# A transformer layer with routed experts on eight cores: the shared expert's second layer ahead of the routed blocks, and a fourth weight lane

## What was changed

The shared second layer and the biases' product with the gates run before block 0 and are added to x in SBUF there; the gates are transposed in the last half of the shared first layer; sw2 and the biases are loaded before that. fmB, which holds the shared hidden values (now in the order of the tokens), is then free and holds the fourth lane of W13 and W2; lanes are 12 blocks long instead of 16. The first layers are cast into DRAM whole, so a block's first layer is one gather and no longer two. In the tail only the gathered y is added. The casts of the last experts stand behind the load of sw2.

```diff
-LANES = 3
-LANE_BLOCKS = 16
+LANES = 4
+LANE_BLOCKS = 12
...
-    W13 = [warena[:, 8192:16384], fmA[:, 0:8192], warena[:, 0:8192]]
-    W2 = [warena[:, 16384:20480], fmA[:, 8192:12288], fmA[:, 12288:16384]]
-    SW2 = warena[:, 0:8192]
+    W13 = [fmA[:, 0:8192], warena[:, 0:8192], warena[:, 8192:16384], fmB[:, 0:8192]]
+    W2 = [fmA[:, 8192:12288], warena[:, 16384:20480], fmA[:, 12288:16384], fmB[:, 8192:12288]]
+    SW2 = warena[:, 8192:16384]
...
+    def hs(fcg, t0, t1):
+        at = t0 // 512 * 4096 + fcg * 512 + t0 % 512
+        return fmB[:, at: at + t1 - t0]
...
         def cast_ahead(x):
-            for c0 in range(0, AHEAD, AHEAD // AHEAD_DMAS):
+            for c0 in range(0, 8192, 8192 // CAST_DMAS):
...
+        e.wait_ge(*pe.of("sh3", 0, 3, 3))
+        e.dma_start(out=pieces(SW2), in_=pieces(W["sw2"])).then_inc(landed("sw2"), 16)
+        for x in range(14, NE):
             cast_ahead(x)
...
         def gather_hidden(s):
             b, lane = block_of(s), s % LANES
-            e.indirect_dma_start(out=W13[lane][:, 0:AHEAD], out_offset=None, in_=w13_bf,
-                                 in_offset=bass.IndirectOffsetOnAxis(ap=widx[:, b:b + 1], axis=0),
-                                 bounds_check=lim, oob_is_err=False).then_inc(landed(f"w13_{lane}"), 16)
-            e.indirect_dma_start(out=W13[lane][:, AHEAD:8192], out_offset=None, in_=W["w13b"],
+            e.indirect_dma_start(out=W13[lane], out_offset=None, in_=w13_bf,
                                  in_offset=bass.IndirectOffsetOnAxis(ap=widx[:, b:b + 1], axis=0),
                                  bounds_check=lim, oob_is_err=False).then_inc(landed(f"w13_{lane}"), 16)
...
         e.wait_ge(*dve.of("widx"))
-        e.wait_ge(landed("ahead"), 16 * AHEAD_DMAS * NE)
-        e.wait_ge(*pe.of("sh3", 0, 3, 3))
+        gather_output(1)
+        e.wait_ge(landed("ahead"), 16 * CAST_DMAS * NE)
+        e.wait_ge(*pe.of("sh3", 1, 1, 3))
         gather_hidden(0)
-        gather_output(0)
...
+        e.wait_ge(*pe.of("sh3", 1, 2, 3))
+        gather_output(0)
+        e.wait_ge(*pe.of("sh3", 1, 3, 3))
         gather_hidden(1)
...
+        gather_output(2)
+        e.wait_ge(*pe.of("sy", NTT - 1))
         gather_hidden(2)
-        gather_output(2)
+        gather_hidden(3)
+        gather_output(3)
...
-            if s == NBLK - 3:
-                e.wait_ge(*pe.of("bh", s, 1))
-                e.dma_start(out=pieces(SW2), in_=pieces(W["sw2"])).then_inc(landed("sw2"), 16)
...
+        for ts in range(NTT):
+            pc, pd = sybanks(ts)
+            e.wait_ge(*dve.of("shm", 19 + ts // 4 * 4))
+            if ts >= 2:
+                e.wait_ge(*dve.of("sye1", ts - 2))
+            if ts == 1:
+                e.wait_ge(*dve.of("shm", 30))
+            gT = gateT[0:17, ts * 128:(ts + 1) * 128]
+            group2(pc[:, :], pd[:, :],
+                   [hs(fcg, ts * 128, (ts + 1) * 128) for fcg in range(8)],
+                   [SW2[:, fcg * 1024: fcg * 1024 + 512] for fcg in range(8)],
+                   [SW2[:, fcg * 1024 + 512:(fcg + 1) * 1024] for fcg in range(8)],
+                   pre_c=[(gT, b2all[0:17, 0:512])], pre_d=[(gT, b2all[0:17, 512:1024])]
+                   ).then_inc(*pe.tick("sy", ts))
+            if ts == 11:
+                block_transpose(0)
+
         e.wait_ge(*dve.of("shm", 31))
-        e.wait_ge(*dve.of("bo3"))
         for s in range(NBLK + 1):
...
-        for ts in range(NTT + 1):
-            if ts < NTT:
-                shared_out(ts)
-            if ts >= 1:
-                experts_out(ts - 1)
+        for ts in range(NTT):
+            experts_out(ts)
```

More of the change, by code:

```diff
@@ L21 @@
 FDFF = 1024
-AHEAD, AHEAD_DMAS = 7168, 4
+CAST_DMAS = 4
 RFF_SCALE = math.sqrt(2.0 / 64.0) * math.sqrt(math.exp(-0.5))
@@ L55 @@
     "wv": [128, 8192], "woT": [128, 8192],
-    "w13a": [NE * 128, AHEAD], "w13b": [NE * 128, 8192 - AHEAD], "w2": [NE * 128, 4096],
+    "w13": [NE * 128, 8192], "w2": [NE * 128, 4096],
     "sw13": [2, 128, 8192], "sw2": [128, 8192],
 }
-LANES = 3
-LANE_BLOCKS = 16
+LANES = 4
+LANE_BLOCKS = 12
 NBLK = (2 * N - NE) // 128 + NE
@@ L119, in program @@
     W = {k: nc.dram_tensor(k, shp, F32, kind="ExternalInput").ap() for k, shp in WEIGHT_SHAPES.items()}
-    w13_bf = nc.dram_tensor("w13_bf", [NE * 128, AHEAD], BF16, kind="Internal").ap()
+    w13_bf = nc.dram_tensor("w13_bf", [NE * 128, 8192], BF16, kind="Internal").ap()
     ln2_dr = nc.dram_tensor("ln2_dr", [N, D], BF16, kind="Internal").ap()
@@ L220, in program @@
     ssil = [hbuf[:, 4096:5120].bitcast(F32), pPT[:, 0:1024].bitcast(F32)]
-    gateT = [xg[3], xg[0]]
-    b2all = xg[1]
+    gateT = hbuf[0:32, 0:2048]
+    b2all = pPT[:, 1024:2048]
     brow0 = pPT[0:1, 0:1024]
@@ L272, in ybanks, with sybanks @@
         return (psC, psD) if ts % 2 == 0 else (psF, psH)
+    def sybanks(ts):
+        return (psC, psF) if ts % 2 == 0 else (psG, psB)
+    def hs(fcg, t0, t1):
+        at = t0 // 512 * 4096 + fcg * 512 + t0 % 512
+        return fmB[:, at: at + t1 - t0]
     wv_nat, wo_t = warena[:, 0:8192], warena[:, 8192:16384]
@@ L399, in cast_ahead @@
         def cast_ahead(x):
-            for c0 in range(0, AHEAD, AHEAD // AHEAD_DMAS):
-                c1 = c0 + AHEAD // AHEAD_DMAS
-                e.dma_start(out=w13_bf[x * 128:(x + 1) * 128, c0:c1], in_=W["w13a"][x * 128:(x + 1) * 128, c0:c1]
+            for c0 in range(0, 8192, 8192 // CAST_DMAS):
+                c1 = c0 + 8192 // CAST_DMAS
+                e.dma_start(out=w13_bf[x * 128:(x + 1) * 128, c0:c1], in_=W["w13"][x * 128:(x + 1) * 128, c0:c1]
                             ).then_inc(landed("ahead"), 16)
@@ L408, in cast_shared @@
                         ).then_inc(landed(f"sw13_{half}"), 16)
-        for x in range(0, 11):
+        for x in range(0, 10):
             cast_ahead(x)
@@ L413, in gpsimd_program @@
         cast_shared(0)
-        for x in range(11, 13):
+        for x in range(10, 12):
             cast_ahead(x)
@@ L417, in gpsimd_program @@
         cast_shared(1)
-        for x in range(13, NE):
+        for x in range(12, 14):
+            cast_ahead(x)
+        for i in range(7):
+            e.wait_ge(landed(f"ln2s{i}"), LN2_STORES[i])
+        e.dma_start(out=b2all[0:16, :], in_=W["L0_ffn_b2"]).then_inc(landed("b2"), 16)
+        e.dma_start(out=b2all[16:17, :], in_=W["L0_ffn_sb2"][None, :]).then_inc(landed("b2"), 16)
+        e.wait_ge(*pe.of("sh3", 0, 3, 3))
+        e.dma_start(out=pieces(SW2), in_=pieces(W["sw2"])).then_inc(landed("sw2"), 16)
+        for x in range(14, NE):
             cast_ahead(x)
@@ L443, in gather_output @@
                                  bounds_check=lim, oob_is_err=False).then_inc(landed(f"w2_{lane}"), 16)
-        for i in range(7):
-            e.wait_ge(landed(f"ln2s{i}"), LN2_STORES[i])
         e.memset(xg[0], 0.0).then_inc(*pool.tick("xz", 0))
@@ L463, in gpsimd_program @@
         gather_x(3)
-        e.wait_ge(*pe.of("sh3", 1, 1, 3))
+        e.wait_ge(*pe.of("sh3", 1, 2, 3))
+        gather_output(0)
+        e.wait_ge(*pe.of("sh3", 1, 3, 3))
         gather_hidden(1)
-        e.wait_ge(*pe.of("sh3", 1, 2, 3))
-        gather_output(1)
-        e.wait_ge(*pe.of("sh3", 1, 3, 3))
+        gather_output(2)
+        e.wait_ge(*pe.of("sy", NTT - 1))
         gather_hidden(2)
-        gather_output(2)
+        gather_hidden(3)
+        gather_output(3)
         e.wait_ge(*pe.of("btr", 0))
@@ L482, in gpsimd_program @@
                 gather_output(s - 1 + LANES)
-            if s == NBLK - 3:
-                e.wait_ge(*pe.of("bh", s, 1))
-                e.dma_start(out=pieces(SW2), in_=pieces(W["sw2"])).then_inc(landed("sw2"), 16)
-        e.wait_ge(*pe.of("btr", NBLK - 1))
-        e.dma_start(out=b2all[0:16, :], in_=W["L0_ffn_b2"]).then_inc(landed("b2"), 16)
-        e.dma_start(out=b2all[16:17, :], in_=W["L0_ffn_sb2"][None, :]).then_inc(landed("b2"), 16)
         for i in range(NY):
@@ L749, in tensor_program, with turn_gates @@
             attend(qi)
+        def turn_gates(b4):
+            if b4 == 0:
+                e.wait_ge(*dve.of("gw"))
+                e.wait_ge(*dve.of("idf"))
+                e.wait_ge(*act.of("lnev", 2, NTT - 1))
+            else:
+                e.wait_ge(*act.of("gtev", b4 - 1))
+            transposes([psE_f[0:16, i * 128:(i + 1) * 128] for i in range(4)],
+                       [gatew[:, (b4 * 4 + i) * 16:(b4 * 4 + i + 1) * 16] for i in range(4)],
+                       idf).then_inc(*pe.tick("gtr", b4))
         for half in range(2):
@@ L802, in tensor_program @@
                         m.then_inc(*pe.tick("bsel"))
+                    if 24 <= j < 28:
+                        turn_gates(j - 24)
         def block_transpose(s):
@@ L815, in block_hidden @@
             if w == 0:
-                e.wait_ge(landed(f"w13_{s % LANES}"), 32 * (s // LANES + 1))
+                e.wait_ge(landed(f"w13_{s % LANES}"), 16 * (s // LANES + 1))
                 e.wait_ge(*act.of("xtev", s))
```

(33 more changed lines are left out.)

## What the kernel has to compute

```python
x = x + attention(layernorm(x))            # per core: [2048, 1024]
xf = layernorm(x)
logits = xf @ gate_w.T                     # 16 experts, two are taken for each token
gatew = one_hot(top2(logits)) * normalised sigmoid scores      # [2048, 16]
y = 0
for e in range(16):                        # routed experts, DFF = 512
    h = silu(xf @ w1[e].T + b1[e]) * (xf @ w3[e].T + b3[e])
    y = y + gatew[:, e:e+1] * (h @ w2[e].T + b2[e])
hs = silu(xf @ sw1.T + sb1) * (xf @ sw3.T + sb3)               # shared expert, 1024 wide
y = y + hs @ sw2.T + sb2
x = x + y
```

## The kernel as it stood

| | us |
|---|---|
| median of 3 runs (range) | 913.7 (878.53 to 933.96) |
| the profiled execution | 877.19 |
| its span, slowest of 8 cores (fastest) | 875.4 (836.8) |
| TensorE busy | 720.5 (82%) |
| VectorE busy | 393.0 (45%) |
| DMA queue of GpSimd, share of 16 engines | 73.4% |
| bytes moved by the core's DMA | 163.92 MB |

### Profiler output for the unedited kernel

How to read it: one execution, slowest core, us unless ns; L and a number is a source line. 1 busy time by engine, 2 the same in 40 slices (tenths; PEclk the granted TensorE clock), 3 DMA queues, 4 the chain that set the end, 5 groups by cost and what they waited for, 6 DMA issues and landing times.

```text
span 875.4 us, 16699 instructions; the slowest of 8 cores (836.8 to 875.4 us)
## 1 busy us (share of the span) xinstructions
PE 720.5 (82%) x6036; PEld 424.1 (48%) x6036; DVE 393.0 (45%) x762; ACT 247.9 (28%) x508; POOL 266.9 (30%) x304
## 2 busy tenths in 40 slices
PE   1467899999799999898887598659889879878983
PEld 1233333334445444444775476547667667653331
DVE  5865734437655476321232133213332333344877
ACT  2567413354442421112232122112222222220000
POOL 0570000000010300042454255435554555314540
PEclk9879999999999999999899899889999999999997
DMA  8999999999979999988669998992792797977997
GB/s 261 261 154 107 110 117 110 105 111 122 145 109 171 140 135 116 110 210 204 155 213 252 209 248 211 266 193 89 234 240 86 222 254 242 231 170 261 304 305 306
DMA packets 54127, 163.92 MB, mean 187 GB/s; under 512 B 19817, under 2 KB 19945, under 8 KB 49440
## 3 DMA queue, kind: packets, MB, share of 16 engines
q0 software_dynamic: 39136, 115.45, 73.4%
q1 hardware_dynamic: 10368, 33.25, 10.5%
q10 hardware_dynamic: 4544, 14.16, 4.4%
HBM read 328.50 MB, written 66.58 MB: 451 GB/s over the span
## 4 chain that ended last, share of the span: by engine, by line
PE 56%; DMA 20%; issue 9%; DVE 8%; POOL 3%; ACT 3%; another core or an unknown queue 0%; DVEq 0%; SPq 0%; ACTq 0%; POOLq 0%
PE psA L539 8%; PE psB L539 7%; DMA warena<-w,hbuf 6%; DMA fmA<-y_dr,hbuf 5%; PE psG L539 4%; DMA fmA<-w,hbuf 4%; DMA warena<-w13b,hbuf 3%; PE psC L551 3%; PE psH L539 3%; PE psD L539 3%; PE psD L552 3%; PE psE L558 3%; PE psF L689 2%; PE psF L551 2%; DMA biasf<-biases 2%
## 5 line engine op out<-in xcount | busy, mean ns | idle before, releaser
L539 PE MATMUL psB<-hbuf,warena 128*128 128x128 bf16 x992 | 64.9, 223 | 13.0 <-issue 7.9
L407 POOL DMA_DIRECT2D warena<-sw x2 | 1.1, 548 | 223.7 <-PE psE L558 223.7
L539 PEld LDWEIGHTS psB<-hbuf,warena 128*128 128x128 bf16 x992 | 59.5, 100 | 19.3 <-issue 17.0
L426 POOL DMA_INDIRECT stage<-ln_dr,hbuf x24 | 24.1, 1006 | 108.8 <-DVE hbuf L1435 58.7
L499 POOL DMA_INDIRECT fmA<-y_dr,hbuf x32 | 33.7, 1053 | 54.9 <-DVE xres L1473 22.5
L1045 ACT COPY hbuf<-psE 128x1024 bf16<-128x1024 bf16 x47 | 48.3, 1027 | 2.2 <-PE psE L558 1.8
L539 PE MATMUL psA<-hbuf,warena 128*128 128x128 bf16 x512 | 35.3, 234 | 13.7 <-DMA warena<-w13b,hbuf 12.2
L558 PE MATMUL psE<-idbf,stage 128*128 128x128 bf16 x304 | 27.1, 235 | 22.8 <-DVE stage L1124 20.9
L1458 DVE SCALAR_TENSOR_TENSOR hbuf<-psB,hbuf 128x128 bf16<-128x128 f32 x32 | 9.8, 347 | 78.2 <-PE psB L539 55.3
L432 POOL DMA_INDIRECT warena<-w_bf,hbuf x31 | 30.6, 988 | 44.6 <-PE psB L539 13.4
L539 PEld LDWEIGHTS psA<-hbuf,warena 128*128 128x128 bf16 x512 | 33.8, 106 | 18.6 <-issue 16.2
(11 more groups left out here) (386 smaller groups left out, 1763.8 us busy)
## 6 DMA issues: line engine op xcount, KB each, us to landing
w_bf<-w13a POOLq DMA_DIRECT2D x64, 448.0 KB, 77.8
y_dr<-hbuf SPq DMA_DIRECT2D x16, 512.0 KB
y_dr<-pPT SPq DMA_DIRECT2D x16, 512.0 KB
out<-xres ACTq DMA_DIRECT2D x16, 512.0 KB, 9.4
y_dr<-scr SPq DMA_DIRECT2D x15, 512.0 KB
warena<-sw POOLq DMA_DIRECT2D x3, 2048.0 KB, 16.9
xres<-x_in SPq DMA_DIRECT2D x4, 1024.0 KB, 25.3
xres<-x_in ACTq DMA_DIRECT2D x3, 1024.0 KB, 18.8
```

The source lines that it names most:

```text
L426: e.indirect_dma_start(out=xg[s % NX], out_offset=None, in_=ln2_dr, in_offset=bass.IndirectOffsetOnAxis(ap=gidx[:, b:b + 1], axis=0), boun ...
L539: m = e.matmul(ps, l, r, start=first and i == 0, stop=final and i == n - 1)
```

## Timing with the edit

Run time went up by 3.1%.

The changed kernel takes 906.44 us (median of 4 runs, 904.92 to 912.18). Its ratio to the kernel before, from runs made side by side, is 1.0309 (95% interval 1.0224 to 1.0393): about 3% slower.

What follows compares the result with a forecast made beforehand. It took the loop to stay near its DMA work, with clustered loads holding blocks up, and the tail to be held by gathers and stores. 875 + 64 (front) - 43 (loop) - 3 (tail) = 893 us, range 876 to 912.

Steps and rivals of the forecast that it cites:

- 64 us in front: Ahead of block 0: the shared second layer (62 us), gates' transposes and start add 64 us, nothing else on the path.
- The tail gives back little: Tail after the last block: gathers and stores start no earlier, DMA engines 88% busy, so 90 us become about 87.
- The strongest way to the other side: Whole kernel: four lanes hide every load, loop 312 us, tail 70, end at 857; faster by over 2% had chance 0.07.
- The loop, 43 us shorter: Routed loop: fourth lane, no w13b gather and no sw2 load shrink it by some 43 us, to 332.
- An estimated 270 us: DMA busy time in the routed loop: 300 us before, 270 after, with clustered loads still holding blocks up.
- Undisturbed, 6.6 us a block, 312 us for the loop: TensorE in the routed loop: 80 matmuls a block, 47 blocks and last output layer; about 63 of 375 us are stalls.
- The larger casts should delay nothing: Casts ahead of the loop: 14% more columns end later, but under the shared second layer, so no delay.

Runs made afterwards that it cites:

- the bare tail: The kernel before with the shared second layer's 288 matmuls and 32 additions left out of the tail, loads and transposes kept: ratio 1.0037.

## Review

### Why the prediction was right on two stages and short on the loop and the sum

The main cause of the 3.1% is the move of the shared second layer from the tail to the front of the routed loop. It stood beside a tail that the DMA engines bound, where it cost nothing: left out there, the kernel took 1.0037 (0.9996 to 1.0078) of its time. In front of the loop it takes 67 us of TensorE's time. Made alone, with three lanes and the old casts, the move cost 6.4% (1.0641, interval 1.0565 to 1.0718), 56 us, with the DMA engines 51% busy beside it on core 5. Whole casts under it gave back 21 us (to 1.0399) and the fourth lane perhaps 8 more (to 1.0309).

**64 us in front: right.** The forecast was 64 us between the shared first layer and block 0. Measured, it is 67 us on the core that was slowest before.

**"The tail gives back little", 90 to 87 us: right.** That core's tail takes 90 us, and the slowest core's 86. The strongest way to the other side was a tail of 70 us once VectorE is free of the shared additions. Those additions and their matmuls left out by themselves gave nothing: on core 1 the tail took 88 us, and VectorE waited 42.3 us for gathered y in place of 11.3.

**The loop, 43 us shorter: this is the step that failed.** The kernel's time is that of the core that ends last. That is core 5, and its loop went from 360 to 340 us, 20 us shorter. The sum was made on core 1 and handed on as the kernel's time. There the number came out, 376 to 330 us, but not by the mechanism: the fourth lane (a fourth buffer for an expert's weights) and the gathers left out were to take away waits for loads, and those waits were 31.5 us before and 33.6 after. What went was idle time of TensorE for which the profile names no releaser, 33.0 to 5.8 us, then 9 us behind ScalarE and VectorE, and 12 us of busy time. That the number was met there is luck. Of the 11 us between the forecast's 893 and the profiled span of 904, 6 are the difference between the two cores, and 5 stand already on core 1 (898), where front, tail and loop were each off by 3 us or less.

**"An estimated 270 us" of DMA work in the loop: the term under that step, mis-sized.** Measured it is 330 x 0.89 = 294 us on core 1 and 340 x 0.92 = 313 us on core 5, where it was 302 in the kernel before. The gather of the columns cast on the way and the load of sw2 did leave the loop, but four lanes of 12 blocks can load an expert more often than three of 16: 9.43 MB more on core 5, three loads of 3.15 MB, with the lanes as the only difference, and its loop was 335 us with three lanes and 340 with four. On the two cores where the fourth lane spares a load the loop fell by 38 and 32 us, on the other core with three loads more it grew by 7.

**"Undisturbed, 6.6 us a block, 312 us for the loop": wrong as a floor.** On core 1 the stretch that gave the pace held idle time without a releaser. At full pace the changed kernel's chain on core 5 shows 5.75 us a block, 270 us for 47, and core 2 ran its loop in 303 us. So against that pace core 1's loop lost some 105 us and not 63, and it still loses 60, core 5's 70. Of that 34 and 50 us are waits for loads.

**"The larger casts should delay nothing": true of the order, not of the cost.** In the changed kernel block 0's weights are asked for at 433 us, in the kernel before at 378, and the moved stage covers it. But that only says that two delays lie beside each other. With the moved stage's matmuls left out of the changed kernel, the loop started at 450 us, not at 412, and only 16 us were saved (1.0124). With the load of sw2 left out as well, 25 us more were (0.9845). With whole casts alone in the kernel before, the loop started 14 us later and was 13 us shorter, and the time stayed (1.0009).

The span of a core can be split into what its DMA engines work and what they idle. This is bookkeeping and no cause by itself, but it shows where each part of the change acts. On core 5 the kernel before works 783 us and idles 82. The move alone leaves the work at 781 and raises the idle time to 128. The whole change lowers the idle time to 44, better than before, but has put the work up to 860. Whole casts alone (4.17 MB more) put it from 783 to 802, and the fourth lane (9.43 MB more) from 813 to 860 with the idle time going from 89 to 44. So on this core the fourth lane's depth did what it was made for, and the work that came with it took back all that it gave.

The forecast had slower by over 2% at 0.43 and within 2% at 0.50. It said 18 us over the 875 of core 1's span, and the longest span came out 29 over; in the kernel's time it said 13 us over some 880, and the chip says 27. The side was right, the size too small.

What stays open: the size of the fourth lane's gain, as its two intervals overlap, and what the idle time without a releaser is. It stood on cores 0 to 3 alone, 21 to 38 us of the loop in the kernel before and in that with the bare tail, against at most 2.1 us on cores 4 to 7, and it was all but gone (at most 7.6 us) in every kernel that gathers a first layer in one piece. A start of the loop with the fifth block's tokens gathered ahead of the weights of lanes 2 and 3 was not tried; TensorE waited 7.1 us for them on core 5.

### What to carry to other kernels

Before work is moved away from a stage, take it out of that stage and time it: here 67 us of TensorE's and 20 us of VectorE's work beside a DMA-bound tail were worth nothing, and moved by themselves to the new place they cost 56 us. In a kernel whose DMA engines are as busy as here (783 of 865 us on core 5), keep an account of their work and their idle time for each variant: deeper buffers lowered the second, but the split into more lanes (on five of eight cores) and more bytes cast ahead raised the first. Sum the stages of several cores, not only of the slowest, when the data decide how much each core loads, and look in the trace at what released each wait before a stage's gain is put down to one cause.

### What the runs showed of the hardware that was not expected

- In the casting stretch the engines are 101% busy by the trace at 123 GB/s written; in the loop, where most bytes are copied as they are, 92% busy at 249 GB/s. So a written byte cost about double there. The casts also go from DRAM to DRAM, and no run separates the two. With the load of sw2 left out, 2 MB written, the first gather behind it was issued 26 us sooner.
- A small gather issued behind large ones landed late: 256 KB of tokens issued 1.3 us after the last of three weight gathers landed 20.7 us later, and TensorE stood still for 7.1 us of it.
- TensorE's idle time can depend on the die. In the loop of the kernel before, it stood idle without a releaser for 25 to 38 us on cores 0 to 3 and for 0.3 to 0.7 us on cores 4 to 7; with whole casts alone it is 0.2 to 3.2 us on all eight.
- Without matmuls the granted TensorE clock reads 0.50 to 0.52 over the whole tail (1.2 GHz of 2.4), against 0.92 before. It costs nothing here, but it pulls the mean clock of the changed kernel's core 1 from 0.955 to 0.911, which says nothing of how fast its matmuls ran: in the shared stages the clock is 1.00 in both kernels.
